# Winograd conv output step: four DVE operations in a chain, or one ACT, two POOL and two DVE passes

**Profile.** One profiled execution on the slowest core, in us unless ns is written; L12 is line 12 of the kernel. 1 busy time (PEld: TensorE's weight loads), 2 busy tenths in 40 slices (PEclk: granted clock), 3 DMA queues, 4 the chain that ended last, 5 costly groups with the idle time before them and its releaser, 6 DMA issues.

```text
span 3626.5 us, 141183 instructions
## 1 busy us (share of the span) xinstructions
PE 3415.0 (94%) x57227; PEld 2799.3 (77%) x57227; DVE 3045.9 (84%) x7552; ACT 2630.5 (73%) x5857; POOL 2322.2 (64%) x3674
## 2 busy tenths in 40 slices
PE   2999999999999999999999999999999999999997
PEld 1778778778778778778777778777778778788785
DVE  5788888888888888888888888888888888888885
ACT  1777777777777777777777777777777777777772
POOL 4476666766666766666766666766667766657763
PEclk9999999999999999999999999999999999999998
DMA  2011101111101111101111111111111111111001
GB/s 57 20 30 33 33 25 30 36 33 36 33 25 30 36 33 36 33 23 33 35 34 35 28 28 33 33 35 36 28 28 33 33 36 33 30 25 33 18 18 29
DMA packets 213331, 113.75 MB, mean 31 GB/s; under 512 B 8784, under 2 KB 212688, under 8 KB 212688
## 3 DMA queue, kind: packets, MB, share of 16 engines
q1 hardware_dynamic: 212688, 104.72, 11.0%
HBM read 53.31 MB, written 51.38 MB: 29 GB/s over the span
## 4 chain that ended last, share of the span: by engine, by line
PE 51%; DVE 23%; POOL 12%; issue 11%; ACT 2%; SPq 0%; DVEq 0%; POOLq 0%; DMA 0%; ACTq 0%
PE conv_ps L994 14%; PE qkv_ps L875 10%; PE attn_ps L913 7%; PE probsT_ps L899 7%; PE scores_ps L888 5%; DVE s_sb L743 4%; POOL s_sb L404 3%; DVE plane_lo L755 3%; PE misc_ps L875 2%; DVE s_max L748 2%; DVE x_b L791 2%; PE misc_ps L961 2%; PE misc_ps L957 2%; PE misc_ps L951 2%; POOL x_n L444 1%
## 5 line engine op out<-in xcount | busy, mean ns | idle before, releaser
L404 POOL TENSOR_TENSOR s_sb<-s_sb,s_max 113x392 f32<-113x392 f32 x1024 | 1027.7, 1004 | 1127.6 <-DVE s_max L748 1123.2
L899 PE MATMUL probsT_ps<-ident,probs 113*128 113x113 f32 x4096 | 586.4, 265 | 72.6 <-ACT probsT L466 72.5
L460 ACT ACTIVATE probs<-s_sb 113x392 f32<-113x392 f32 x1024 | 551.6, 539 | 128.3 <-POOL s_sb L404 124.8
L432 POOL TENSOR_TENSOR plane<-x_n 128x224 f32<-128x224 f32 x896 | 601.3, 692 | 18.7
L913 PEld LDWEIGHTS attn_ps<-v,probsT 128*49 128x49 f32 x16384 | 465.4, 125 | 181.9 <-issue 160.3
L748 DVE TENSOR_REDUCE s_max<-s_sb 113x8 f32<-113x392 f32 x1024 | 574.6, 561 | 35.3
L527 ACT COPY v<-qkv_ps 64x256 f32<-64x256 f32 (+2 forms) x1280 | 393.6, 327 | 287.7 <-PE qkv_ps L875 281.6
L466 ACT COPY probsT<-probsT_ps 128x392 f32<-128x392 f32 x1024 | 489.5, 478 | 144.6 <-PE probsT_ps L899 140.4
L743 DVE TENSOR_TENSOR s_sb<-scores_ps,bias 113x392 f32<-113x392 f32 x1024 | 564.7, 551 | 8.1 <-PE scores_ps L888 8.1
L913 PE MATMUL attn_ps<-v,probsT 128*49 128x34 f32 x16384 | 566.5, 214 | 3.5 <-DVE o_sb L719 0.6
L899 PEld LDWEIGHTS probsT_ps<-ident,probs 113*128 113x128 f32 x4096 | 431.4, 141 | 129.3 <-ACT probs L460 86.0
(11 more groups left out here) (142 smaller groups left out, 6706.9 us busy)
## 6 DMA issues: line engine op xcount, KB each, us to landing
x_in<-in_x_dram SPq DMA_DIRECT2D x224, 224.0 KB, 2.8
out_dram<-x_out SPq DMA_DIRECT2D x224, 224.0 KB, 2.5
x_b<-in_L_conv_w_dram SPq DMA_DIRECT2D x1, 576.0 KB
x_b<-L_conv_pruning_mask_dram SPq DMA_DIRECT2D x1, 576.0 KB
x_n<-_conv_rel_pos_table_dram SPq DMA_DIRECT2D x14, 10.7 KB
x_n<-in_mask_dram SPq DMA_DIRECT2D x1, 196.0 KB
w_in<-n_L_conv_qkv_weight_dram SPq DMA_DIRECT2D x1, 192.0 KB
ident<-in_ident_dram SPq DMA_DIRECT2D x1, 64.0 KB
```

What stands on the lines that cost most here:

```text
L404: nc.gpsimd.tensor_tensor(s, s, top, ALU.subtract).then_inc(sub_ready, 1)
L432: last = nc.gpsimd.tensor_tensor(plane[:, t % 2, j], *sums[j])
L460: nc.scalar.activation(probs[0:QP, slot % 2, :, :, 0:N], s_sb[0:QP, slot % 4], ACT.Exp)\
L899: last = nc.tensor.transpose(probsT_ps[:, w * 128:w * 128 + QP], probs[0:QP, u % 2, w].rearrange("p e m -> p (e m)"), ident[0:QP, 0:QP])
```

**Old kernel.**

| what | value |
|---|---|
| median of three runs | 3631.72 us |
| profiled execution, its own time and its span | 3628.35 us, 3626.5 us |
| TensorE (PE) busy | 3415.0 us, 94% |
| VectorE (DVE) busy | 3045.9 us, 84% |
| ScalarE (ACT) busy | 2630.5 us, 73% |
| GpSimd (POOL) busy | 2322.2 us, 64% |
| PE busy within 400 to 3400 us | 2899.94 of 3000 us |
| PE busy within 2011 to 2041 us | every stretch of 6 us full |
| PE busy within 2005 to 2011 us (after the Newton steps of the first norm) | 4.89 of 6 us |
| PE busy within 2059 to 2065 us (after those of the second norm) | 4.80 of 6 us |
| granted TensorE clock | 0.995 |

**Reference program.**

```python
# x: (32, 56, 56, 128) f32
x = x + window_attention(group_norm(x))     # 7x7 windows, shift 3, 8 heads of 16, bias table and mask
x = x + conv3x3(group_norm(x), w_eff)       # SAME, 128 -> 128 channels
# w_eff = scale[out channel] * sign(w), times a pruning mask; group_norm: 32 groups of 4 channels
```

**Change tried.** ACT takes planes 0 and 1 of a tile out of PSUM in one pass of 448 elements per partition, multiplied by `wc_scale`. POOL forms their sum and difference (two passes of 224). DVE adds the residual to both (`with_x`, 448), and then the outer two planes from PSUM, scaled, in one pass (`result`, 448). So that this comes out right, the planes are reordered (the middle ones are 0 and 1) and the weights of the last one are negated. `result` now holds even rows and odd rows apart, and each tile is stored in four transfers in place of one. TensorE waits at n = 0 for ACT's pass over the tile before and at n = 18 for DVE's last one.

```diff
-PLANE_ORDER = (1, 0, 2, 3)
...
-        m_1, m_sum, m_diff = sb("m_1", [128, PP]), sb("m_sum", [128, PP]), sb("m_diff", [128, PP])
-        conv_y = sb("conv_y", [128, TPAIRS, 2, W])
+        m_mid = sb("m_mid", [128, 2, PP])
+        both = sb("both", [128, 2, PP])
+        with_x = sb("with_x", [128, 2, PP])
...
-        out_tiles = out.rearrange("n (t a) w c -> n t (a w) c", t=TILES).rearrange("n t (s p) c -> n t p s c", p=SP_)
+        out_tiles = out.rearrange("n (t h r a) w c -> n t a r w h c", t=TILES, h=2, r=2, a=2)
...
-                            sp.dma_start(out_tiles[img, t], x_out[:, t * SUB:(t + 1) * SUB, :]).then_inc(x_stored[t], 16)
+                            for a in range(2):
+                                for r in range(2):
+                                    sp.dma_start(out_tiles[img, t, a, r], x_out[r * W:(r + 1) * W, t * SUB + 2 * a:t * SUB + 2 * a + 2, :])\
+                                        .then_inc(x_stored[t], 16)
...
+                    for t in range(TILES):
+                        turn, at = half_done(t)
+                        if u == at and live(i, -1 - turn):
+
+                            number = (i - 1 - turn) * TILES + t
+                            pool.wait_ge(mid_ready, number + 1)
+                            need(pool, with_x_ready, number)
+                            for a, op in enumerate((ALU.add, ALU.subtract)):
+                                nc.gpsimd.tensor_tensor(both[:, a], m_mid[:, 0], m_mid[:, 1], op).then_inc(both_ready, 1)
...
                             act.wait_ge(conv_half, number + 1)
-                            need(act, conv_sums, number * 4)
-                            nc.scalar.copy(m_1[:], conv_ps[:, 1, 0:PP]).then_inc(m1_ready, 1)
+                            need(act, both_ready, number * 2)
+                            nc.scalar.activation(m_mid[:], conv_ps[:, 0:2, 0:PP], ACT.Identity, scale=wc_scale[:])\
+                                .then_inc(mid_ready, 1)
...
-            step(vec.tensor_tensor(u0, g0, g2, ALU.add))
-            step(vec.tensor_tensor(u1, u0, g1, ALU.add))
-            step(vec.tensor_tensor(u2, u0, g1, ALU.subtract))
-            step(vec.tensor_scalar(wc_u[:, KW:3 * KW, :], wc_u[:, KW:3 * KW, :], 0.5, None, ALU.mult))
-            step(vec.tensor_copy(u0, g0))
-            step(vec.tensor_copy(u3, g2))
+            step(vec.tensor_tensor(u2, g0, g2, ALU.add))
+            step(vec.tensor_tensor(u0, u2, g1, ALU.add))
+            step(vec.tensor_tensor(u1, u2, g1, ALU.subtract))
+            step(vec.tensor_scalar(wc_u[:, 0:2 * KW, :], wc_u[:, 0:2 * KW, :], 0.5, None, ALU.mult))
+            step(vec.tensor_copy(u2, g0))
+            step(vec.tensor_scalar(u3, g2, -1.0, None, ALU.mult))
...
-                    for t in range(TILES):
-                        turn, at = half_done(t)
-                        if u == at and live(i, -1 - turn):
-
-                            number = (i - 1 - turn) * TILES + t
-                            dve.wait_ge(m1_ready, number + 1)
-                            need(dve, conv_sums, number * 4)
-                            vec.tensor_tensor(m_sum[:], m_1[:], conv_ps[:, 0, 0:PP], ALU.add).then_inc(conv_sums, 1)
...
-                            m = [conv_ps[:, j, 0:PP] for j in range(PLANES)]
-                            y = [conv_y[:, :, odd, :] for odd in range(2)]
+                            dve.wait_ge(both_ready, (number + 1) * 2)
+                            dve.wait_ge(xc_ready, (img + 1) * len(XC_AT))
+                            need(dve, conv_out, number)
+                            vec.tensor_tensor(with_x[:].rearrange("p a (r w) -> p a r w", w=W),
+                                              both[:].rearrange("p a (r w) -> p a r w", w=W),
+                                              flat(x_c)[:, t * TP:(t + 1) * TP]
+                                              .rearrange("p (r a w) -> p a r w", a=2, w=W), ALU.add).then_inc(with_x_ready, 1)
+                            dve.wait_ge(with_x_ready, number + 1)
                             dve.wait_ge(conv_ready, number + 1)
-                            dve.wait_ge(conv_sums, number * 4 + 1)
-                            need(dve, conv_out, number)
-                            vec.tensor_tensor(m_diff[:], m_1[:], m[2], ALU.subtract).then_inc(conv_sums, 1)
-                            vec.tensor_tensor(y[0], m[2].rearrange("p (r w) -> p r w", w=W),
-                                              m_sum[:].rearrange("p (r w) -> p r w", w=W), ALU.add).then_inc(conv_sums, 1)
-                            dve.wait_ge(conv_sums, number * 4 + 2)
-                            vec.tensor_tensor(y[1], m_diff[:].rearrange("p (r w) -> p r w", w=W),
-                                              m[3].rearrange("p (r w) -> p r w", w=W), ALU.subtract).then_inc(conv_sums, 1)
-                            dve.wait_ge(conv_sums, number * 4 + 4)
-
-                            dve.wait_ge(xc_ready, (img + 1) * len(XC_AT))
                             if t > 0 or not isinstance(img, int) or img > 0:
 
                                 before = i - turn + (tile_turned(t - 1)[0] if t > 0 else tile_turned(TILES - 1)[0] - 1)
                                 dve.wait_ge(misc_ready, misc_number(before, "tout", (t - 1) % TILES) + 1)
-                            vec.scalar_tensor_tensor(out=result[:], in0=conv_y[:].rearrange("p r a w -> p (r a w)"),
-                                                     scalar=wc_scale[:], in1=flat(x_c)[:, t * TP:(t + 1) * TP],
+                            vec.scalar_tensor_tensor(out=result[:].rearrange("p a r w -> p a (r w)"),
+                                                     in0=conv_ps[:, 2:4, 0:PP], scalar=wc_scale[:], in1=with_x[:],
                                                      op0=ALU.mult, op1=ALU.add).then_inc(conv_out, 1)
...
-                    j, (part, dx) = PLANE_ORDER[n // (3 * KW)], divmod(n % (3 * KW), KW)
+                    j, (part, dx) = n // (3 * KW), divmod(n % (3 * KW), KW)
                     if n == 0:
-                        need(pe, conv_sums, (img * TILES + k) * 4)
+                        need(pe, mid_ready, img * TILES + k)
+                    if n == 2 * 3 * KW:
+                        need(pe, conv_out, img * TILES + k)
                     half, rest = divmod(n, 2 * 3 * KW)
```

More of the change, by code:

```diff
@@ L198, in build_block @@
         x_c = sb("x_c", [128, H, W])
-        result = sb("result", [128, TP])
+        result = sb("result", [128, 2, TPAIRS, W])
         x_n = sb("x_n", [128, H + 2, W])
@@ L280, in build_block @@
         conv_ready = sem("conv_ready")
-        m1_ready = sem("m1_ready")
-        conv_sums = sem("conv_sums")
+        mid_ready = sem("mid_ready")
+        both_ready = sem("both_ready")
+        with_x_ready = sem("with_x_ready")
         conv_out = sem("conv_out")
         x_tiles = x.rearrange("n (t a) w c -> n t (a w) c", t=TILES).rearrange("n t (s p) c -> n t p s c", p=SP_)
-        out_tiles = out.rearrange("n (t a) w c -> n t (a w) c", t=TILES).rearrange("n t (s p) c -> n t p s c", p=SP_)
+        out_tiles = out.rearrange("n (t h r a) w c -> n t a r w h c", t=TILES, h=2, r=2, a=2)
         def flat(t):
@@ L353, in body @@
                             sp.wait_ge(misc_free, misc_number(i, kind, t) + 1)
-                            sp.dma_start(out_tiles[img, t], x_out[:, t * SUB:(t + 1) * SUB, :]).then_inc(x_stored[t], 16)
+                            for a in range(2):
+                                for r in range(2):
+                                    sp.dma_start(out_tiles[img, t, a, r], x_out[r * W:(r + 1) * W, t * SUB + 2 * a:t * SUB + 2 * a + 2, :])\
+                                        .then_inc(x_stored[t], 16)
             over_images(sp, body)
             for t in range(TILES):
-                sp.wait_ge(x_stored[t], 16 * IMGS)
+                sp.wait_ge(x_stored[t], 4 * 16 * IMGS)
         @block.gpsimd
@@ L428, in body @@
                         d = [rows[:, t * TPAIRS + j // 2:(t + 1) * TPAIRS + j // 2, j % 2, :] for j in range(4)]
-                        sums = ((d[0], d[2], ALU.subtract), (d[1], d[2], ALU.add),
-                                (d[2], d[1], ALU.subtract), (d[1], d[3], ALU.subtract))
+                        sums = ((d[1], d[2], ALU.add), (d[2], d[1], ALU.subtract),
+                                (d[0], d[2], ALU.subtract), (d[1], d[3], ALU.subtract))
                         for j in (2 * half, 2 * half + 1):
@@ L487, in misc @@
                         act.wait_ge(misc_ready, number + 1)
-                        need(act, x_stored[t], 16 * img)
+                        need(act, x_stored[t], 4 * 16 * img)
                         nc.scalar.copy(x_out[:, t * SUB:(t + 1) * SUB, :],
@@ L956, in misc @@
                     for s in range(SUB):
-                        last = nc.tensor.transpose(misc_ps[0:SP_, s * C:(s + 1) * C], result[:, s * SP_:(s + 1) * SP_], ident[:])
```

(1 more changed line is left out.)

**Predicted.** TensorE was taken to bound the kernel. A gain of 13 to 29 us at the second norm, partly shared with the 11.7 us wait, less 13 us at the first, summed to about 20 us: 3612 us, range 3580 to 3645.

**Outcome.** Change in run time: +0.92%.

The kernel became slower: two runs took 3663.06 and 3665.14 us, 3664 us in the mean, against a median of 3632.47 us for the kernel before (four runs by now). The ratio of the runs is 1.0092, with a 95% interval of 1.0075 to 1.0108. It leaves out two further runs of the changed kernel, of 10,691 and 13,091 us, for which no cause is known; none of the kernels run later showed the like. The profiled execution took 3663.06 us, with a span of 3661.0 us, 34.5 us more than the 3626.5 us of the kernel before.

The account below looks back on a forecast made before the run.

Parts of the forecast that it names:

- TensorE bounds the kernel, and only gaps around the norms can change: Whole kernel: TensorE busy 94% of the span, idling 3.5 us an image, almost all just behind the two norms' Newton steps.
- DVE gets 190 us less to do: DVE's sums and result pass, 2.2 us a tile, become two passes of 1.35 us: 0.85 us less for 224 tiles.
- Around the second norm POOL idles, so less DVE work there moves the Newton steps up by 0.4 to 0.9 us: Second norm: DVE leads while POOL idles 2.24 us before its subtraction; shorter DVE work gains 13 to 29 us over 32 images.
- The wait of 11.7 us at a tile's start goes, and POOL has room: Tile start: the wait for DVE's sums goes, partly the same gain; POOL takes 310 us more, having 1123 us of waits.
- Around the first norm about 0.4 us an image is lost, since POOL leads there: First norm: 1.38 us of new POOL passes meet 0.95 us of idle time before the subtraction, losing 13 us in all.
- Four stores in place of one cost nothing: Output stores of each tile: four transfers carry the same bytes as one, on queues that are mostly idle.
- The way to the other side: Behind the Newton steps: late POOL holds DVE's new pass and next maxima, losing 1 to 1.5 us an image net; 3650 us.

**Why the prediction was wrong.**

The forecast was 3612 us (3580 to 3645, faster by over 0.2% with a chance of 0.52); the kernel took 3664 us, 0.9% more than before. The main cause: at one tile of seven, POOL's two new passes run while DVE forms the variances of the second group norm, and DVE instructions with two tensor inputs from SBUF are held while such a POOL instruction runs. The pair of variance instructions went from 0.35 to 1.19 us, TensorE's wait for it from 0.55 to 1.39 us, and TensorE's waits for the variances from 19.1 to 45.0 us in the whole program: 26 of the 34.5 us between the two profiled executions. Holding just these POOL passes back until the variances were formed brought the changed kernel from 3664 to 3640 us; the same two passes on dummy data, added to the kernel before at that place alone, brought it from 3635.8 to 3663.4 us; and the changed kernel with those small instructions rewritten to read one tensor took 3617.3 us.

Step by step:

- **TensorE bounds the kernel, and only gaps around the norms can change.** Nearly so. Measured by the starts of TensorE's scores matmuls, all the growth of the changed kernel within an image lay in units 6-7 (0.84 us) and 24-27 (0.53 us) of the 32 of an image, right at and behind the two norms. TensorE's idle time before was 3.6 us an image, 0.55 us of it the wait for the second norm's variances, in front of the Newton steps and not behind them. The sum had no term for that wait, and it is the one that grew. It had none for the end of the program either, where the last image's work stands alone and takes 6 us more. But leaving DVE's four sums out altogether gave 54 us, part of it in units 20-21, where the profile shows no idle time of TensorE, so DVE's time counted at more places than those I named.
- **DVE gets 190 us less to do.** This step failed: its busy time fell from 3045.9 to 3020.6 us. Without the four sums the kernel had 252 us less, because they start 0.30 us apart (2053.22 and 2053.52 us, say) and overlap each other and their neighbours; I had counted them at full length, 340 us. The new pass was put at 0.65 us and took 0.94 us on average over the span, 210 us in all, from 0.62 us alone up to 1.26 us while POOL ran. The norm's small instructions grew by 34 us (`gn_dev` from 29.8 to 38.6 us, `gn_var` from 30.2 to 55.6 us).
- **Around the second norm POOL idles, so less DVE work there moves the Newton steps up by 0.4 to 0.9 us.** This is the step that decided the outcome, and it failed. It promised 13 to 29 us and put POOL's new passes at nothing there. I took idle time of POOL for room, and asked only what waits for POOL, not what runs beside it. Taking one sum from in front of the deviation gave nothing, as the deviation ended with POOL's subtraction in both kernels; the shorter sum step behind it gave 0.16 us in units 8-9 and 0.09 in 10-11; the collision took 0.84 us.
- **The wait of 11.7 us at a tile's start goes, and POOL has room.** The wait went, but nearly all of it (11.4 us) lay behind the last scores matmuls, and in its place a wait of TensorE for the result grew from 3.8 to 19.1 us. That stretch took 87.3 us in place of 81.2. POOL, which waits 1123 us for maxima in the rest of the program, has no such room there: its passes are on the chain that ends last, and the new ones with them. With passes on dummy data at six tiles of seven in the kernel before, the stretch grew to 87.8 us. No run takes this loss away by itself.
- **Around the first norm about 0.4 us an image is lost, since POOL leads there.** This held, in size and mechanism: POOL's idle time in front of the steps was used up, the first Newton step came 0.33 us later, and units 24-25 lost 0.34 us. Units 26-27 lost 0.19 us more, for which no cause is shown.
- **Four stores in place of one cost nothing.** Nearly so, though no run put the stores back alone. Every tile has them, and within an image no units but those at the norms grew. From the end of ACT's last copy to the end of the span, with only the last stores left, it was 3.0 us before and 3.4 us after.
- **The way to the other side.** I had named POOL holding up DVE's new pass by a dependence. That exists (82.7 us of waits, 102 times), but most of the loss came from instructions that do not depend on POOL's passes at all. Its price was also added up wrong: 1 to 1.5 us more lost than won in each of 32 images is 3664 to 3680 us and not 3650. That 3664 us was measured is luck and does not speak for it.

The Trainium skill bears on this in SBUF — State Buffer, section "SBUF: two separate sides": DVE and GpSimd share a pair of SBUF ports as "an **exclusive lock**, not a bandwidth split", which a DVE instruction with two SBUF inputs and a GpSimd instruction that reads SBUF contend for, and the second one is blocked for all of the first. The traces agree on the length of the hold: the second variance instruction, of one element, took 0.69 us and ended at 2066.81 us, where the POOL pass ended at 2066.79. They do not show which came first, as by their starts that instruction was 0.02 us ahead of the pass that held it (2066.12 and 2066.14 us). Read beside the timeline before the change, that rule would have named the variances as what the new passes hold up.

**What to carry to other kernels.**

Idle time of GpSimd is no free room: before moving work to it, look in the timeline for the DVE instructions with two SBUF tensor inputs that will run beside it, the shortest ones on the critical chain first, since a one-element instruction can cost as much as the whole GpSimd pass. Such a collision can be moved by a wait (24 us here) or removed by giving the DVE instruction one tensor input and per-partition scalars (47 us here, in part from holds that the kernel had before the change). Look at the end of the program by itself, too: an engine with room in every image can be the one that the last image waits for (6 us here). When several DVE instructions go, count the distance between their starts and not their lengths.

**What the runs showed of the hardware.**

- How long a DVE instruction took beside POOL depended on where its inputs lay. With two tensors from SBUF the spread was wide: `with_x` 619 to 1264 ns, `plane_lo` 616 to 1095, `tok_lo` 553 to 1281, and up to 1773 ns in the kernel with extra POOL passes. With one input in PSUM, or only one tensor, it was narrow in the same kernel: `s_sb` 502 to 567 ns, `s_max` 560 to 564. The copy into `x_c`, of 896 elements from one SBUF tensor, was in between, with 617 to 755 ns.
- The same instruction on the same 128x448 elements, `result`, took 683 to 973 ns with both tensors in SBUF (kernel before) and 683 to 686 ns with one of them in PSUM (kernel after).
- Per-partition scalars from SBUF did not count as a second input: the rewritten variance instruction took 262 to 274 ns in all 128 executions.
- POOL is held as well: its new pass took from 647 up to 1065 ns, and beside DVE's `plane_lo` a pair took 1.67 us in place of 1.27.
